# Two graph layers on one core: the degree taken from the first layer by a column of ones, x1 scaled ahead of its turn

## The diff under test

Column 0 of the first layer's features becomes ones. The masked features have their own column 0 subtracted from the other columns, which the row norm undoes, as it doesn't see a shift of a whole row. Column 0 of the first layer's sums is then the row sum of adj, and `deg` is kept for each node from there. ScalarE scales x1 by it, tile by tile, with nodes on partitions, ahead of `turn_x1`; `spread_degree`, `pick` and VectorE's `scale_own` go, and the w product has 64 columns in place of 65. `times_w` of a pair moves from behind the second to behind the first group of the next pair, `turn_x1` from ahead of a pair's groups to behind its second one, and VectorE's `normalise` now stands ahead of `close_columns` for every pair behind the first.

```diff
-        Z = [psum[:, 2 * n:2 * n + 2, 0:TPB * (D + 1)].rearrange("p r (c w) -> p r c w", w=D + 1) for n in range(2)]
-        DEG = [psum[:, 0, :], psum[:, 2, :]]
+        Z = [psum[:, 2 * n, :].rearrange("p (t d) -> p t d", d=D) for n in range(2)]
...
+        scaled_x1 = [closing_operands[:, 2 + q, :].rearrange("p (t d) -> p t d", d=D) if q < 2 else
+                     feats[:, (2 + q % 2) * PT:(3 + q % 2) * PT, 0:D] for q in range(PAIRS)]
...
# ScalarE
+            def scale_own(q):
+
+                m = order[q]
+                act.wait_ge(x1_ready, 2 * m + 2)
+                act.wait_ge(nat_read, 2 * (2 * m + 2))
+                if q < 2:
+                    act.wait_ge(up_out, 2 * (NB - 1))
+                elif q < 4:
+                    act.wait_ge(block_used, step_end[-1])
+                else:
+                    act.wait_ge(x1t_done, q - 1)
+                for t in range(PT):
+                    tile = m * PT + t
+                    nc.scalar.activation(scaled_x1[q][:, t, :], feats[:, tile, D:2 * D], ACT.Copy,
+                                         scale=deg[:, tile:tile + 1]).then_inc(own_scaled, 1)
...
             for k in range(NB):
 
+                if k == NB - 1:
+                    scale_own(0)
...
             for q in range(PAIRS):
-                if q not in SPREAD_BY_PE:
-                    send_degree(q)
-                else:
-                    copy_own(q)
+                if q >= 1:
+                    clip_z(q - 1)
+                copy_own(q)
+                if q + 1 < PAIRS:
+                    scale_own(q + 1)
                 if q >= 1:
                     finish(q - 1)
+            clip_z(PAIRS - 1)
             finish(PAIRS - 1)
...
# VectorE
-                nc.vector.scalar_tensor_tensor(out=u_stage[:, part], in0=u_stage[:, part], scalar=P_DROP,
-                                               in1=x_stage[:, part], op0=ALU.is_ge,
-                                               op1=ALU.mult).then_inc(masked, 1)
+                then(nc.vector.scalar_tensor_tensor(out=u_stage[:, part], in0=u_stage[:, part], scalar=P_DROP,
+                                                    in1=x_stage[:, part], op0=ALU.is_ge, op1=ALU.mult))
+                kept = u_stage[:, part].rearrange("p (t d) -> p t d", d=D)
+                nc.vector.tensor_tensor(kept[:, :, 1:D], kept[:, :, 1:D],
+                                        kept[:, :, 0].unsqueeze(2).to_broadcast([P, CT, D - 1]),
+                                        ALU.subtract).then_inc(masked, 1)
...
-                nc.vector.tensor_tensor(h, agg, feats[:, tiles, D:2 * D], ALU.add).then_inc(nat_read, 1)
-                dve.wait_ge(nat_read, k + 1)
+                nc.vector.tensor_tensor(h[:, :, 1:D], agg[:, :, 1:D], feats[:, tiles, D + 1:2 * D],
+                                        ALU.add).then_inc(nat_read, 1)
+                nc.vector.tensor_scalar(deg[:, tiles], agg[:, :, 0], 1.0, 1.0, ALU.add, ALU.max).then_inc(nat_read, 1)
+                then(nc.vector.tensor_copy(h[:, :, 0], feats[:, tiles, D]))
+                dve.wait_ge(nat_read, 2 * (k + 1))
...
             for q in range(PAIRS):
-                if q - 1 in SPREAD_BY_PE and q - 1 > 0:
+                if q >= 1:
                     normalise(q - 1)
-                    close_columns(q)
+                close_columns(q)
+                if q >= 1:
                     finish(q - 1)
-                    scale_own(q)
-                elif q >= 1:
-                    close_columns(q)
-                    normalise(q - 1)
-                    scale_own(q)
-                    finish(q - 1)
-                else:
-                    close_columns(q)
-                    scale_own(q)
...
# TensorE
             for q, m in enumerate(order):
-                turn_x1(q)
...
                     if q == 0 and ended == 1:
                         turn_back(NB - 1)
-                    if q - 1 in SPREAD_BY_PE:
-                        if ended == 1:
-                            spread_degree(q - 1)
-                        elif ended == 2:
-                            times_w(q - 1)
-                if q >= 1 and q - 1 not in SPREAD_BY_PE:
-                    times_w(q - 1)
+                    if q >= 1 and ended == 1:
+                        times_w(q - 1)
+                    if ended == 2:
+                        turn_x1(q)
                 grouped[0] += 1
-            spread_degree(PAIRS - 1)
             times_w(PAIRS - 1)
```

More of the change, by code:

```diff
@@ L43 @@
 SHORT = 1
-SPREAD_BY_PE = (0, 1, 2, 3, 4, 5, 6, 7)
 W_STEP = 4
@@ L213, in graph_layers_kernel @@
         ident_two = sb("ident_two", [P, D])
-        w_par = sb("w_par", [P, 2, D + 1])
-        pick = sb("pick", [P, 2, D])
+        w_par = sb("w_par", [P, 2, D])
+        deg = sb("deg", [P, N // P])
         w_lead = sb("w_lead", [P, 2, D])
@@ L234, in graph_layers_kernel @@
         rows_work, rows_squares = (feats[:, n * PT:(n + 1) * PT, 0:D] for n in range(2))
-        spread_deg = [norm_scratch, agg1]
+        scaled_x1 = [closing_operands[:, 2 + q, :].rearrange("p (t d) -> p t d", d=D) if q < 2 else
+                     feats[:, (2 + q % 2) * PT:(3 + q % 2) * PT, 0:D] for q in range(PAIRS)]
         results = [agg2[:, m, :].rearrange("p (t d) -> p t d", d=D) for m in range(PAIRS)]
@@ L245, in graph_layers_kernel @@
         diag_ready = sem("diag_ready")
-        deg_sent = sem("deg_sent")
-        deg_out = sem("deg_out")
+        ones_made = sem("ones_made")
+        own_scaled = sem("own_scaled")
         masked = sem("masked")
@@ L261, in graph_layers_kernel @@
         x1t_done = sem("x1t_done")
-        x1t_out = sem("x1t_out")
         z_done = sem("z_done")
-        z_read = sem("z_read")
         agg_ready = sem("agg_ready")
@@ L304, in _ @@
             nc.gpsimd.memset(agg2[0:D, 0, :], 0.0).then_inc(made, 1)
-            nc.gpsimd.memset(pick[:, :, :], 0.0).then_inc(made, 1)
-            pool.wait_ge(made, 4)
+            pool.wait_ge(made, 3)
             nc.gpsimd.affine_select(out=ident[:, :], in_=ident[:, :], compare_op=ALU.not_equal, fill=1.0,
                                     base=0, pattern=[[-1, P]], channel_multiplier=1).then_inc(made, 1)
-            pool.wait_ge(made, 5)
+            pool.wait_ge(made, 4)
             nc.gpsimd.tensor_tensor(ident_two[:, :], ident[:, 0:D], ident[:, D:2 * D],
@@ L326, in _ @@
                 act.wait_ge(masked, c + 1)
-                nc.scalar.activation(feats[:, tiles, 0:D], u_stage[:, part].rearrange("p (t d) -> p t d", d=D),
+                nc.scalar.activation(feats[:, tiles, 1:D],
+                                     u_stage[:, part].rearrange("p (t d) -> p t d", d=D)[:, :, 1:D],
                                      ACT.Copy, scale=1.0 / (1.0 - P_DROP)).then_inc(xd_ready, 1)
@@ L351, in load_weights @@
                     own = slice((1 - par) * D, (2 - par) * D)
-                    act.dma_start(w_par[agg, par, 0:D], w[D:2 * D, :]).then_inc(w_loaded, 16)
+                    act.dma_start(w_par[agg, par, :], w[D:2 * D, :]).then_inc(w_loaded, 16)
                     act.dma_start(w_lead[agg, par, :], w[D, :].partition_broadcast(D)).then_inc(w_loaded, 16)
-                    act.dma_start(w_par[own, par, 0:D], w[0:D, :]).then_inc(w_loaded, 16)
+                    act.dma_start(w_par[own, par, :], w[0:D, :]).then_inc(w_loaded, 16)
                     act.dma_start(w_lead[own, par, :], w[0, :].partition_broadcast(D)).then_inc(w_loaded, 16)
@@ L361, in load_bias @@
                     own = (1 - par) * D
-                    act.dma_start(w_par[own:own + 1, par, 0:D], b.unsqueeze(0)).then_inc(bias_loaded, 16)
+                    act.dma_start(w_par[own:own + 1, par, :], b.unsqueeze(0)).then_inc(bias_loaded, 16)
+            def scale_own(q):
[12 more added lines that the diff above has]
+                                         scale=deg[:, tile:tile + 1]).then_inc(own_scaled, 1)
             for k in range(NB):
+                if k == NB - 1:
+                    scale_own(0)
                 if k == W_STEP:
@@ L384, in _, with clip_z, finish @@
                 nc.scalar.activation(stat[:, 3, 0:TPB], stat[:, 2, 0:TPB], ACT.Sqrt).then_inc(ln_std, 1)
-            def finish(q):
+            def clip_z(q):
                 act.wait_ge(z_done, q + 1)
-                nc.scalar.activation(rows_work.rearrange("p (r c) d -> p r c d", c=TPB), Z[q % 2][:, :, :, 0:D],
-                                     ACT.Relu).then_inc(positive, 1)
+                nc.scalar.activation(rows_work, Z[q % 2], ACT.Relu).then_inc(positive, 1)
                 act.wait_ge(sq_ready, 2 * q + 1)
                 nc.scalar.activation(stat[:, 1, :], stat[:, 0, :], ACT.Sqrt).then_inc(norm_ready, 1)
+            def finish(q):
                 act.wait_ge(centred, q + 1)
@@ L406, in finish @@
                               agg2[:, order[q], :]).then_inc(stored, 16)
[L408 to L417, removed]
             def copy_own(q):
@@ L465, in shift_weights @@
```

(31 more changed lines are left out.)

## What the kernel has to compute

```python
# x (8192, 64), adj (8192, 8192), u (8192, 64), W (128, 64), b (64)
x_drop = x * (u >= 0.1) / 0.9
x1 = layernorm(x + adj @ x_drop)                  # over the 64 features, eps 1e-5
deg = clip(sum(adj, axis=1) + 1.0, 1.0, None)
h_neigh = (adj @ x1 + x1) / deg
out = relu(concat([x1, h_neigh], axis=1) @ W + b)
y = out / maximum(norm(out, axis=1), 1e-12)
return layernorm(x1 + y)
```

## Baseline

| | |
|---|---|
| median of three runs | 973.2 us |
| the profiled execution's own time, its span | 974.23 us, 972.4 us |
| PE busy | 926.4 us (95%) |
| DVE, ACT busy | 185.2 us, 72.6 us |
| the chain that ended last | PE 85%, DMA 9%, DVE 3%, ACT 1% |
| PE waits for adj blocks at L680 | 13.9 us in 12 waits |
| ACT L400, scaling of 128x64 by one value a partition | x56, 14.1 us busy, mean 334 ns |

### One profiled run, no edit

The page is one execution under the profiler, slowest core; times in us unless marked ns, Lnnn a source line. Parts: engine busy times, 40 slices in busy tenths (PEclk is TensorE's granted clock), DMA queues, the critical chain, the costliest instruction groups (busy, mean ns, idle before and its releaser), DMA issues.

```text
span 972.4 us, 10862 instructions
## 1 busy us (share of the span) xinstructions
PE 926.4 (95%) x4768; PEld 421.4 (43%) x4768; DVE 185.2 (19%) x401; ACT 72.6 (7%) x169; POOL 28.8 (3%) x74
## 2 busy tenths in 40 slices
PE   4689999999999999999999999999999999998992
PEld 1123333434456665444444444444444444443441
DVE  1010022212211211111100111011011010054666
ACT  2101200000000000000000000000000000013332
POOL 1000000000000000000000000000000000000000
PEclk9899999999999999999999999999999999998996
DMA  9999999999999999999999899899899878899900
GB/s 364 420 422 421 421 421 421 421 421 412 420 421 392 380 391 375 408 370 350 405 371 412 339 377 361 310 423 354 310 417 404 308 255 308 274 411 394 399 25 22
DMA packets 50516, 353.18 MB, mean 363 GB/s; under 512 B 6180, under 2 KB 6180, under 8 KB 8228
## 3 DMA queue, kind: packets, MB, share of 16 engines
q1 hardware_dynamic: 48672, 350.25, 90.3%
q10 hardware_dynamic: 1796, 2.23, 0.6%
HBM read 350.36 MB, written 2.10 MB: 362 GB/s over the span
## 4 chain that ended last, share of the span: by engine, by line
PE 85%; DMA 9%; DVE 3%; SPq 1%; ACT 1%; issue 1%; ACTq 0%; DVEq 0%
PE psum L680 37%; PE psum L691 22%; PE psum L733 17%; DMA adj_slots<-in_adj 7%; PE psum L747 3%; PE psum L749 2%; DMA adj_slots<-in_u 2%; PE psum L796 1%; PE psum L813 1%; PE psum L705 1%; SPq L296 1%; PE psum L782 1%; SPq L285 0%; DVE feats L582 0%; DVE stat L585 0%
## 5 line engine op out<-in xcount | busy, mean ns | idle before, releaser
L680 PE MATMUL psum<-adj_slots,feats 128*64 128x512 f32 x1896 | 612.1, 600 | 23.8 <-DMA adj_slots<-in_adj 13.9
L733 PE MATMUL psum<-adj_slots,feats 128*64 128x512 f32 x808 | 354.0, 592 | 0.0
L680 PEld LDWEIGHTS psum<-adj_slots,feats 128*64 128x64 f32 x1896 | 213.7, 138 | 252.0 <-issue 196.5
L691 PE MATMUL psum<-adj_slots,feats 128*64 128x512 f32 x1088 | 259.5, 596 | 0.4 <-DVE feats L500 0.4
L691 PEld LDWEIGHTS psum<-adj_slots,feats 128*64 128x64 f32 x1088 | 106.7, 138 | 126.6 <-issue 117.0
L733 PEld LDWEIGHTS psum<-adj_slots,feats 128*64 128x64 f32 x808 | 110.0, 137 | 84.3 <-issue 79.4
L516 DVE TENSOR_TENSOR agg<-psum,agg 128x512 f32<-128x512 f32 (+1 forms) x49 | 33.8, 690 | 365.7 <-PE psum L691 268.6
L747 PE MATMUL psum<-adj_slots,feats 128*64 128x512 f32 x152 | 68.6, 594 | 1.7 <-DMA adj_slots<-in_adj 1.6
L749 PE MATMUL psum<-adj_slots,feats 128*64 128x512 f32 x152 | 68.7, 594 | 0.0
L317 POOL TENSOR_TENSOR adj_slots<-adj_slots,ident 128x128 f32<-128x128 f32 x64 | 27.1, 454 | 813.9 <-PE psum L680 813.9
L491 DVE TENSOR_TENSOR norm_scratch<-psum,feats 128x256 f32<-128x256 f32 x16 | 6.8, 425 | 215.6 <-PE psum L705 215.6
(11 more groups left out here) (61 smaller groups left out, 213.6 us busy)
## 6 DMA issues: line engine op xcount, KB each, us to landing
adj_slots<-in_adj SPq DMA_DIRECT2D x330, 1024.0 KB, 9.8
adj_slots<-in_x SPq DMA_DIRECT2D x4, 512.0 KB, 14.6
adj_slots<-in_u SPq DMA_DIRECT2D x4, 512.0 KB, 15.3
out<-agg ACTq DMA_DIRECT2D x8, 256.0 KB, 3.9
w_par<-in_w ACTq DMA_DIRECT2D x4, 16.0 KB, 9.1
w_lead<-in_w ACTq DMA_DIRECT2D x4, 16.0 KB, 9.9
w_par<-in_b ACTq DMA_DIRECT2D x2, 0.2 KB
```

What stands on the lines that cost most here:

```text
L680: yield nc.tensor.matmul(UP[k % 2][h * D:(h + 1) * D, :], feats[:, v.j * TPB + t, 0:D], blk[:, t, :], start=not seen[h], stop=not todo[h])
L691: yield nc.tensor.matmul(bank[h * D:(h + 1) * D, :], feats[:, v.j * TPB + t, D:2 * D], blk[:, t, :], start=not seen[h], stop=last and t == ...
L733: done = nc.tensor.matmul(LOW[k % 2], feats[:, v.j * TPB + t, D:2 * D], adj_slots[:, v.slot, t, :], start=not lows, stop=lows == lows_todo ...
```

## Expected

TensorE was taken to set the pace in the closing stage from 845 us on. Savings of 6.5 + 6.0 + 4 = 16.5 us gave about 956.5 us, range 953 to 962.

## Timing with the edit

The edit saved 1.6% of the run time.

The changed kernel takes 956.73 us, the kernel before 972.81 us in the same comparison (four runs each): a ratio of 0.9836, 95% interval 0.9819 to 0.9853, so 16.1 us less. The profiled execution took 956.73 us, its span is 954.9 us; before it was 972.4 us, 17.5 us more, as the execution traced there (974.23 us) was 1.4 us above the median.

The account below looks back on a forecast made before the run.

Parts of the forecast that it names:

- Spreads, 7 x 0.93 us: Closing stage from 845 us: seven of eight degree-spread products leave TensorE's stream, 0.93 us each, saving 6.5 us.
- The wait came from VectorE: Closing stage: VectorE's scaling of x1 delays column sums; without it, w products earlier, wait and slow stretch go, 6.0 us.
- Each w product one group earlier: Closing stage: with this and without VectorE's scaling, column sums come just in time, 6.0 us saved together.
- The tail, 4 us: Last column group to last relu: 9.75 us falls to 5.8 with the sixth w product a group earlier, 4 us saved.
- Nothing elsewhere: Outside closing stage and tail: no change, as mask subtraction falls in adjacency waits and 0.3 us per row norm is covered.
- ScalarE takes 64 scalings without becoming the pacer: Closing stage: scalings, some 2 us a pair, fit into 12.1 us; if ScalarE lags, about 993 us (slower 0.03).

## Looking back

### Why the prediction was right, and where its account of the wait missed

The prediction was 956.5 us, in a range of 953 to 962, from three savings: the products that spread the degree leave TensorE's stream (6.5 us), the wait for column sums and the slow stretch behind it go (6.0 us), the tail shortens (4 us); 973.2 less their 16.5 us is 956.7, put down as about 956.5. It took 956.73 us. The traces give 13.0 us in the closing stream, where 12.5 were forecast, and 4.5 us between the last column group and the last relu (9.75 to 5.30 us).

**Main cause: the spread products are gone from between a pair's column sums and its w product, their own TensorE time and the earlier call for the sums with them.** With a spread-shaped product put back beside each w product the changed kernel took 962.63 us, with only the w product moved back 958.3 us, with both in their old places (and VectorE's first normalise behind the second pair's sums, as before) 967.24 us, 10.5 of the 16.1 us. The two parts alone make 7.5 us, and most of the other 3.0 us came as waits of 1.76 and 0.76 us in the stream. No run puts back the remaining 5.6 us one by one; in the trace of the kernel before 3.1 us stand as the slow spread and group behind the wait (1.98 and 5.49 us where others took 0.93 and 3.43), and VectorE's scaling taken out of that kernel alone gave 2.1 us (1.3 to 3.1).

- *Spreads, 7 x 0.93 us.* Right: a full pair took 13.04 us in the stream before (from one spread to the next, 903.40 to 916.44) and 12.11 us after (from w product to w product, 893.43 to 905.54), 0.93 us less. A spread-shaped product put back cost 0.86 us a pair, and the kernel got 5.9 us slower; what is left of the 0.93 us is small, and no run shows whether it is the w product's 65th column.
- *The wait came from VectorE, which normalises a pair and scales the next pair's x1 before it can close columns; without the scaling it goes.* This step failed, though its 6.0 us were saved; as far as this cause goes that was luck. Normalise is on the path, but it is so after the change as well. Without the scaling, and with nothing else changed, the kernel before took 969.63 us against 972.5 us, and TensorE still waited 2.32 us of the 2.97, with a slow group of 5.13 us behind it. From the relu of the second pair to the end of the third pair's sums it was 7.5 us before the change and 7.3 us after it. What changed is the time at which TensorE asks: the spread asked 7.9 us after the previous w product for sums that were ready after 10.8 us; now the w product asks 11.2 us after it, and the sums are ready after 10.6 us.
- *Each w product one group earlier brings the sums in time.* Only half: with the w product moved back behind the second group, without a spread, no wait came back in the stream, and the kernel took 958.3 us. With the spread gone either place asks late enough; the earlier one gave 1.6 us in the tail.
- *The tail, 4 us, by the last w product but one coming a group earlier.* (The prediction calls it the sixth, counting from zero.) Nearly right: 4.45 us by the traces, but that w product's place made only 1.6 us of it, and the spread and the scaling behind it went as well. The last relu is now released by ScalarE's scalings of the pair before, as forecast, and what follows it stayed at 11.1 us (943.78 to 954.9; before 961.01 to 972.4, 11.4 us).
- *Nothing elsewhere.* Right: the first product starts 1.3 us later (11.10 against 9.80), behind the longer mask, but the arrival of adjacency blocks sets TensorE's pace in both kernels up to 70 us: its last wait for one of that series ends at 70.09 us before and at 70.30 us after, and the steps end 0.2 us later.
- *ScalarE takes 64 scalings without becoming the pacer.* Right, by 0.6 us at the third pair. Eight of them take 2.02 us and run under TensorE's groups.

That a wait is traced to an operation on the path doesn't show that this operation made it. The Trainium skill, in Perfetto Trace Analysis, section Optimization Strategy, says to find what a gap's semaphore waits for and then to make that dependency start sooner or end faster. The trace agrees with the first half: the gap of 2.97 us ended with the column sums. For the second half the measurement shows a third way: the sums took nearly as long as ever (7.5 and 7.3 us from the relu), and the gap closed because they were asked for 3.3 us later, about a column group.

### What to carry to other kernels

Before a wait is put down to a slow engine, write down two times for it: how long the chain takes that fills the buffer, and how long after its start the consumer asks. Count both from the same event. Here, from the end of the previous w product, the chain took 10.8 us before and 10.6 us after, 3.3 us of it until the relu began, while the time to the asking went from 7.9 to 11.2 us, since an intermediate product had been the first to ask. A value that an earlier stage can yield at little cost (here a row sum, by a column of ones; the steps ended 0.2 us later) can then give back more than the time of the products that it replaces, and the short round of a loop (a pair with two groups where others have three) is a place to look for the wait.

### What was not expected of the hardware

TensorE's granted clock followed the waits, but not at once and not each time. These are stretches of the kernel before, around its wait of 2.97 us (the granted clock is the third number from the end, of full speed):

```profile
884.30:887.26 2.96, 0.00 (x0) 0.00 (x0) 2.83 (x6) 0.63 (x1) 0.00 (x0) 0.86 1.04 438
887.26:889.24 1.98, 1.98 (x6) 0.74 (x8) 1.04 (x3) 0.80 (x4) 0.00 (x0) 0.50 0.98 410
889.24:894.73 5.49, 5.49 (x22) 1.56 (x22) 1.38 (x2) 2.58 (x8) 0.00 (x0) 0.64 0.99 409
```

And of the kernel before without VectorE's scaling, around its wait of 2.32 us:

```profile
884.38:886.70 2.32, 0.01 (x1) 0.00 (x0) 2.22 (x5) 0.63 (x1) 0.00 (x0) 1.00 1.02 430
886.70:887.78 1.08, 1.08 (x6) 0.48 (x8) 0.84 (x2) 0.17 (x1) 0.00 (x0) 1.00 0.99 410
887.78:892.91 5.13, 5.13 (x23) 1.55 (x20) 0.20 (x1) 3.21 (x11) 0.00 (x0) 0.67 1.02 425
```

In the first the clock fell during the wait, and the spread ran at half clock, 1.2 GHz. In the second the wait itself and the spread behind it were at full clock, and the clock fell only when TensorE was at work again, so that the shorter wait still cost 1.7 us (5.13 against 3.43 us). After 1.76 us of idleness, in the changed kernel with spread and w product in their old places, the clock stayed at 1.00, in the wait and over the 5.2 us behind it. The Trainium skill, in TensorE: Matmul & The Clock Gate, section What's actually happening, names two states, 1.2 and 2.4 GHz; the trace agrees in the stretch at 0.50 and those at 1.00, and 0.64 and 0.67 are means over a stretch that the change of state falls into.
